# FP4 feed-forward: the residual added as an identity product in PSUM, the output tile copied out by ScalarE

### Which function is being tuned?

```python
def fp4_quant_dequant(x):                  # blocks of 16 along the last dim
    xb = x.reshape(shape[:-1] + (shape[-1] // BLOCK, BLOCK))
    scale = jnp.maximum(jnp.max(jnp.abs(xb), axis=-1, keepdims=True) / 6.0, 1e-12)
    idx = jnp.searchsorted(_MID, jnp.abs(xb / scale))
    return (_GRID[idx] * jnp.sign(xb / scale) * scale).reshape(shape)

def _L1_ffn_ref(x, w_gate, w_up, w_down):  # 352 x 128, 352 x 128, 128 x 352
    h = silu(fp4_linear(x, w_gate)) * fp4_linear(x, w_up)
    return fp4_linear(h, w_down)           # fp4_linear quantises both operands

x = x + _L1_ffn_ref(_layernorm(x), L1_ffn_w_gate, L1_ffn_w_up, L1_ffn_w_down)
```

### What does the change do?

The residual tile is brought into `ps_out` by a float32 product with the identity matrix, which starts the accumulation; the three down products follow on top of it. The tile is then copied from PSUM to `out_tile` by ScalarE, in its step between the SiLU and the copy of the transposed tile. VectorE's addition is gone. TensorE's wait for `f_out` (that `ps_out` has been read) now stands ahead of its wait for `f_T`.

```diff
--- before.py
+++ after.py
@@ -723,11 +723,18 @@
 
             x_normalise(0, 0)
 
+            def copy_out(b, u):
+                act.wait_ge(f_dn, b + 1)
+                wait_past(act, f_store[u], 4 * (b - u))
+                act.copy(out_tile[:, u, :], ps_out[:, 0, 0:128]).then_inc(f_out, 1)
+
             def step_f(i, u):
                 if not known(i) or i + 1 < B:
                     x_normalise(i + 1, (u + 1) % RING)
                 if not known(i) or 3 <= i <= B + 2:
                     gate_silu(i - 3, (u - 3) % RING)
+                if not known(i) or 3 + FF_LAG <= i <= SLOTS + 2:
+                    copy_out(i - 3 - FF_LAG, (u - 3 - FF_LAG) % RING)
                 if not known(i) or 2 <= i <= SLOTS + 1:
                     copy_T(i - 2, (u - 2) % RING)
                 if not known(i) or i < SLOTS:
@@ -1053,10 +1060,12 @@
                 mm.then_inc(f_gu, 1)
 
             def ff_down(b, u):
+                wait_past(pe, f_out, b)
+                pe.matmul(ps_out[:, 0, 0:128], ident[:], x_res[:, bass.ds(b, 1), :].rearrange("p a d -> p (a d)"),
+                          start=True, stop=False)
                 pe.wait_ge(f_T, b + FF_LAG + 1)
-                wait_past(pe, f_out, b)
                 for c in range(3):
-                    mm = pe.matmul(ps_out[:, 0, 0:128], xhT[:, u % 2, 1 + c, :], w_dnT[:, c, :], start=(c == 0), stop=(c == 2))
+                    mm = pe.matmul(ps_out[:, 0, 0:128], xhT[:, u % 2, 1 + c, :], w_dnT[:, c, :], start=False, stop=(c == 2))
                 mm.then_inc(f_dn, 1)
 
             def step_f(i, u):
@@ -1496,12 +1505,6 @@
                 dve.wait_ge(f_shift, i + 1)
                 dve.scalar_tensor_tensor(row, bound, ROUNDER, shifted[:, u % 2, :], ALU.max, ALU.subtract).then_inc(f_round, 1)
 
-            def add_ff(b, u):
-                dve.wait_ge(f_dn, b + 1)
-                wait_past(dve, f_store[u], 4 * (b - u))
-                x_b = x_res[:, bass.ds(b, 1), :].rearrange("p a d -> p (a d)")
-                dve.tensor_tensor(out_tile[:, u, :], x_b, ps_out[:, 0, 0:128], ALU.add).then_inc(f_out, 1)
-
             def step_f(i, u):
                 if not known(i) or FF_LAG <= i < SLOTS:
                     hidden(i - FF_LAG, (u - FF_LAG) % RING)
@@ -1509,8 +1512,6 @@
                     block_scales(i, u)
                 if not known(i) or 1 <= i <= SLOTS:
                     round_rows(i - 1, (u - 1) % RING)
-                if not known(i) or 3 + FF_LAG <= i <= SLOTS + 2:
-                    add_ff(i - 3 - FF_LAG, (u - 3 - FF_LAG) % RING)
 
             pipelined(dve, step_f, B, 8)
```

### What did one profiled run look like?

The page is one execution under the profiler, slowest core; times in us unless marked ns, Lnnn a source line. Parts: engine busy times, 40 slices in busy tenths (PEclk is TensorE's granted clock), DMA queues, the critical chain, the costliest instruction groups (busy, mean ns, idle before and its releaser), DMA issues.

```text
span 1064.9 us, 23340 instructions
## 1 busy us (share of the span) xinstructions
PE 890.0 (84%) x7015; PEld 613.4 (58%) x7016; DVE 798.6 (75%) x1715; ACT 504.1 (47%) x1401; POOL 451.1 (42%) x408
## 2 busy tenths in 40 slices
PE   3999999997866999999997478788788888737776
PEld 2677777775543566666665246556555555525554
DVE  4799999997657475545443578889888887879997
ACT  3677777774326444444444133334334233236553
POOL 2221221220001633232321777878778544456664
PEclk9999999999775899999999589999999999969999
DMA  3000000070200111111111110000000000000000
GB/s 126 11 12 8 10 10 7 10 277 7 79 1 11 33 43 40 44 39 42 42 40 39 47 30 22 18 20 20 20 20 18 5 7 1 1 1 15 20 20 25
DMA packets 36513, 33.03 MB, mean 31 GB/s; under 512 B 6557, under 2 KB 33181, under 8 KB 36213
## 3 DMA queue, kind: packets, MB, share of 16 engines
q1 hardware_dynamic: 32117, 23.57, 6.9%
q0 software_dynamic: 4352, 8.92, 3.0%
HBM read 23.56 MB, written 8.91 MB: 30 GB/s over the span
## 4 chain that ended last, share of the span: by engine, by line
PE 64%; DVE 24%; issue 6%; ACT 3%; POOL 2%; DMA 1%; DVEq 1%; ACTq 0%; POOLq 0%
PE ps_tr L890 12%; DVE head_max L1408 6%; PE ps_out L905 6%; PE ps_tr L765 6%; PE ps_tr L975 5%; PE ps_nat L1000 4%; PE ps_nat L776 4%; PE ps_tr L959 3%; PE ps_tr L1051 3%; PE ps_nat L898 3%; PE ps_out L786 3%; PE ps_tr L769 3%; DVE shift_hi L1416 3%; PE ps_out L1059 1%; PE ps_tr L841 1%
## 5 line engine op out<-in xcount | busy, mean ns | idle before, releaser
L561 ACT ACTIVATE probs<-ps_tr,neg_max 128x128 f32<-128x128 f32 x512 | 139.3, 387 | 58.6 <-DVE neg_max L1143 44.5
L443 POOL DMA_INDIRECT xg<-tok_z,slot_tok x72 | 70.4, 977 | 213.3 <-PE ps_in L881 136.5
L890 PE MATMUL ps_tr<-gate_up,xgT 128*128 x288 | 139.5, 608 | 2.1 <-ACT xgT L613 2.1
L482 POOL TENSOR_TENSOR gate_up<-gate_up,head_sum 128x1280 f32<-128x1280 f32 x32 | 94.2, 2943 | 81.1 <-DVE head_sum L1404 81.1
L415 POOL TENSOR_TENSOR slotted<-kT,slot_mask 128x512 f32<-128x512 f32 x32 | 33.3, 1042 | 195.3 <-ACT kT L548 195.3
L1319 DVE COPY y_tile<-ps_out 128x128 f32<-128x128 f32 x72 | 21.0, 292 | 102.1 <-PE ps_out L905 102.1
L1143 DVE TENSOR_REDUCE neg_max<-ps_tr 128x4 f32<-128x512 f32 x128 | 82.1, 682 | 19.2 <-PE ps_tr L769 19.0
L1408 DVE TENSOR_REDUCE head_max<-ps_tr 128x64 f32<-128x1024 f32 x64 | 75.0, 1212 | 26.4 <-PE ps_tr L959 26.3
L613 ACT ACTIVATE xgT<-ps_in,beta,gamma 128x128 f32<-128x128 f32 x72 | 32.9, 457 | 128.9 <-PE ps_in L881 128.9
L674 ACT ACTIVATE gate_up<-ps_tr 128x1024 f32<-128x1024 f32 x64 | 62.9, 1022 | 64.4 <-PE ps_tr L975 64.4
L975 PE MATMUL ps_tr<-shift_hi,identb 128*128 128x512 bf16 x128 | 42.7, 419 | 51.7 <-DVE shift_lo L1418 51.7
(11 more groups left out here) (219 smaller groups left out, 2019.2 us busy)
## 6 DMA issues: line engine op xcount, KB each, us to landing
sorted_y<-y_tile SPq DMA_DIRECT2D x72, 64.0 KB, 1.5
ctxT<-ctxT_dram SPq DMA_DIRECT2D x64, 64.0 KB, 1.8
gate_up<-gate_up_dram SPq DMA_DIRECT2D x1, 4096.0 KB
x_res<-x_dram SPq DMA_DIRECT2D x4, 512.0 KB, 5.8
down<-down_dram SPq DMA_DIRECT2D x1, 2048.0 KB
tok_z<-zn SPq DMA_DIRECT2D x8, 256.0 KB, 2.6
out_dram<-down SPq DMA_DIRECT2D x32, 64.0 KB, 1.6
xg<-tok_z,slot_tok POOLq DMA_INDIRECT x72, 2.5
```

Source lines behind the costliest of these rows:

```text
L482: pool.tensor_tensor(part, part, head_sum[:, u % 2:u % 2 + 1, BY_VECTOR:].broadcast_to([P, H, P - BY_VECTOR]), ALU.mult).then_inc(s1_norm_ ...
L561: ins = act.activation(probs_nat[:, s, j, :], ps_tr[:, s, j * P:(j + 1) * P], ACT.Exp, bias=neg_max[:, u % 2, 4 * s + j:4 * s + j + 1])
L890: pe.matmul(ps_tr[:, 2 * (u % 2) + half, :], xgT[:, u, :], gate_up[:, bass.ds(e, 1), half * F:(half + 1) * F].rearrange("p a f -> p (a f)" ...
```

### How fast was the old version?

| what | before |
|---|---|
| median of 3 (range) | 1069.96 us (1066.52 to 1069.99) |
| the profiled execution: time, span | 1066.73 us, 1064.9 us |
| TensorE (PE) busy | 890.0 us, 84% of the span |
| VectorE (DVE) busy | 798.6 us, 75% |
| ScalarE (ACT) busy | 504.1 us, 47% |
| GpSimd (POOL) busy | 451.1 us, 42% |
| mean granted TensorE clock | 0.938 of full speed |
| chain that ended last | PE 64%, DVE 24%, issue 6%, ACT 3% |

### What did the forecast say?

The prediction took VectorE and a closed TensorE-ScalarE ring to limit the feed-forward step nearly equally. Product 5.3 us plus ScalarE's copy 1.7 less 1.0 at the end made 6.0 us more, 1076.0 us, 8 in 10 between 1071.0 and 1081.0.

### What happened to the run time?

Change in run time: +0.51%.

| what | before | after |
|---|---|---|
| median (range), 18 runs each | 1066.64 us (1064.37 to 1069.99) | 1071.87 us (1068.73 to 1075.42) |
| ratio to before, 95% interval | | 1.0051 (1.0036 to 1.0066) |
| profiled execution: time, span | 1066.73, 1064.9 us | 1074.37, 1072.6 us |
| TensorE, VectorE, ScalarE busy | 890.0, 798.6, 504.1 us | 900.0, 797.4, 512.8 us |
| mean granted TensorE clock | 0.938 | 0.938 |

What follows compares the result with a forecast made beforehand.

Steps and rivals of the forecast that it cites:

- The product costs 0.22 us and lies in the ring: FP4 feed-forward, TensorE between gate-up and down: identity product lengthens the TensorE-ScalarE ring from 3.27 to about 3.49 us.
- VectorE leaves the path, and holds some of the steps back before: Feed-forward steps: VectorE loses its 0.28 us addition; steps before average 3.31 us, leaving 0.19 us in each of 28, 5.3 us.
- ScalarE's new copy adds 0.06 us a step, 1.7 us: Feed-forward, after down: new copy ends 0.6 to 0.7 us after it, where the next copy now starts after 0.55.
- The end gives back about 1 us, since the last hidden product no longer stands behind the addition: End of the feed-forward: last hidden product no longer behind an addition waiting for down, about 1 us back.
- The sum as forecast: Whole feed-forward: 5.3 us for the product, 1.7 for ScalarE's copy, less 1.0 at the end, 6.0 us slower.
- The strongest case on the other side: Feed-forward: VectorE alone sets the step, 0.28 us off 28 steps, 1062 us; chance of faster by over 0.5%: 0.06.

### Why was the prediction right, and which of its terms were off?

The main cause of the measured slowdown: the residual's product with the identity, 0.22 us of TensorE stream per step, was placed between the gate-up and the down product, inside a closed ring of TensorE and ScalarE (gate-up 1.45, down 0.67, transposes 0.45, copy of the transposed tile 0.59 us, and the signals between them) that already set the step. Each of the 27 steps that were compared, from the fifth gate-up to the last, became 0.223 us longer by it, 6.02 us in all, shown by adding the product while VectorE still took the tile out of PSUM; doing it twice cost another 6.04 us. With the same product moved behind the transposes, where TensorE waits for ScalarE's copy, the 27 steps took 88.37 us instead of 94.39, and the kernel 1063.98 us instead of 1071.87.

- The forecast was 1076.0 us from a median of 1069.96 us, so 6.0 us slower. Measured were 5.2 us by the medians (1066.64 to 1071.87, ratio 1.0051) and 4.93 us inside the stage. The direction, the mechanism and nearly the size were right. The more numerous runs put the kernel before 3.3 us lower than the three known at first, and that is most of the miss in the absolute time. Whether the loss is above or below 0.5% is not settled: the interval is 0.36% to 0.66%.
- "The product costs 0.22 us and lies in the ring": right. The estimate came from six matmul instructions of the same shape in 0.67 us; the product is two such instructions, and the trace of the changed kernel has 0.22 us for them. The Trainium skill, page "FP8 and Floating Point Precision", section "TensorE Precision Notes", counts four passes through the array for true float32, and "TensorE: Matmul & The Clock Gate", section "Back-to-back issue gap", gives N / 2.4 + 2.5 ns for one isolated matmul at the full clock, not for a stream of weight loads and matmuls; that is 56 ns for 128 columns. If each of the four passes costs that much, the product takes 223 ns, an estimate from those pages; the measured 0.223 us agrees.
- "VectorE leaves the path, and holds some of the steps back before": the first part was right, the second wrong. The forecast took the ring as 3.27 us and the steps before as 3.31, booked the difference of about 0.03 us as VectorE's, and so counted only 0.19 of the 0.22 us. With VectorE still taking the tile out of PSUM and the product added, all 0.223 us came through. What stretched the steps from the ring's 3.23 to 3.30 us on average was something else: a piece of ScalarE's sequencer's work ahead of the copy of the transposed tile (0.07 us in two steps of four), and one slow step at each turn of the loop, which covers four steps (3.45 instead of 3.23 us, and 3.68 instead of 3.45 after the change). In the slow step two such pieces on ScalarE make 0.15 us and TensorE begins 0.08 us later than usual behind the copy. It is there in all kernels, also in the one whose VectorE had neither addition nor copy, so VectorE does not cause it.
- "ScalarE's new copy adds 0.06 us a step, 1.7 us": wrong, and with the wrong sign. The next copy did not start later. Moving the copy to ScalarE took 0.74 us off the 27 steps, with the product (95.13 to 94.39) and without it (89.11 to 88.37). The forecast took the 0.38 us that VectorE's addition began behind the down product as ScalarE's latency too; in fact ScalarE's copy began 0.04 to 0.12 us behind that product (990.93 to 990.97 and 994.39 to 994.51 in the changed kernel) and ended 0.31 to 0.39 us behind it, where 0.6 to 0.7 was forecast, just before the transposes did (991.24 and 994.78 against 991.37 and 994.83). Why the sequencer's piece falls out of the path was not isolated.
- "The end gives back about 1 us, since the last hidden product no longer stands behind the addition": the kind was right, the size too large; the end (from the start of the last gate-up to the last tile read from PSUM) went from 11.37 to 11.02 us, 0.35 us. With the product, and VectorE taking the tile out of PSUM, it was 11.48 us; with ScalarE taking it out and no product it was 10.94, so the move gives 0.43 to 0.46 us and the product takes 0.08 to 0.11. That the wait of the last hidden product is what the move removes was not isolated. The last four identity products did hide in a wait, as said.
- The sum as forecast was 5.3 + 1.7 - 1.0 = 6.0. The measured one is 6.02 - 0.74 - 0.35 = 4.93 us, over 27 steps, as the last of the 28 with both products lies in the end. The term that was mis-sized most is ScalarE's copy: +1.7 stood where -0.74 was found. That the total came within 1.1 us is partly luck: the copy was booked 2.44 us too high, the product 0.7 too low, and the gain at the end 0.65 too high, so the misses partly cancel.
- The strongest case on the other side, that VectorE alone sets the step and its 0.28 us would come off, fell: with VectorE's addition gone, the tile copied out by ScalarE and no product in its place (so the residual is left out), the kernel took 1066.56 us, ratio 0.9994 (0.9976 to 1.0012).

### What carries over to other kernels?

An engine busy for 18.4 of 20 us need not be what sets the step: look for the ring in which each piece releases the next, and add up its pieces; if they make the whole period, they set the step, as long as no other chain grows longer. Here work moved from a full engine into such a ring cost its whole length, although the ring's engine idled 0.68 us in each step. Put such work into that idle gap instead, behind the last instruction that the other engine waits for and ahead of the one that waits for it, and check that its own inputs and buffer are ready by then.

### What did the runs show of the hardware that was not expected?

- The costs in the ring add up almost to the hundredth: the first and the second product cost 6.02 and 6.04 us over 27 steps, and the move of the tile's copy from VectorE to ScalarE took 0.74 us off them both with and without the product. Each of these figures comes from one profiled execution per kernel.
- Part of the scatter between executions may come from the start of this stage, though no two executions of one kernel were compared for it. Ahead of it TensorE idles 10.65 us and the granted clock falls to 0.50 (1.2 of 2.4 GHz); the first gate-up then takes 2.71 us instead of 1.45. In the profiles of four kernels, before and after among them, only the first was slow; in those of the kernel with the product alone and of the one with the product in the gap the second was as well, and the fifth gate-up began 13.61 us after the first instead of 11.93. That is 1.7 us, a third of the effect looked for, and the second gate-up stands ahead of everything in which these kernels differ; therefore the comparison of the steps starts at the fifth gate-up. The first gate-ups (L1051) of the kernel with the product alone, timeline (start us, us, engine line op, names, shapes, idle before):

```profile
950.24 2.71 PE L1051 MATMUL ps_tr<-w_guT,probs 128*128 128x352 f32 x4 [0.68 <-ACT probs L717]
...
954.48 2.71 PE L1051 MATMUL ps_tr<-w_guT,probs 128*128 128x352 f32 x4 [0.67 <-ACT probs L717]
...
958.72 1.45 PE L1051 MATMUL ps_tr<-w_guT,probs 128*128 128x352 f32 x4 [0.67 <-ACT probs L717]
```
